# A state-space scan on Trainium2: the first half's drive kept in PSUM instead of SBUF

**Profile.** The page is one execution under the profiler, slowest core; times in us unless marked ns, Lnnn a source line. Parts: engine busy times, 40 slices in busy tenths (PEclk is TensorE's granted clock), DMA queues, the critical chain, the costliest instruction groups (busy, mean ns, idle before and its releaser), DMA issues.

```text
span 859.0 us, 12720 instructions
## 1 busy us (share of the span) xinstructions
PE 616.2 (72%) x3732; PEld 457.2 (53%) x3738; DVE 643.3 (75%) x1174; ACT 442.0 (51%) x932; POOL 384.0 (45%) x285
## 2 busy tenths in 40 slices
PE   6744055765747887789999999999549666777660
PEld 3221022222233444568989989989438556666550
DVE  3699999999789999859878787897796544554200
ACT  3471024224446887587777777777614333333330
POOL 1223864544206888531101010100036888878872
PEclk9878579779778999899999999999858998988885
DMA  9200000000500000000000000001256877778754
GB/s 282 94 0 0 0 0 0 0 0 0 204 1 0 1 0 1 0 1 1 2 1 2 1 0 0 1 2 37 60 158 157 186 162 159 182 154 183 169 89 68
DMA packets 48953, 50.65 MB, mean 59 GB/s; under 512 B 6690, under 2 KB 45970, under 8 KB 48274
## 3 DMA queue, kind: packets, MB, share of 16 engines
q1 hardware_dynamic: 36482, 33.44, 13.2%
q0 software_dynamic: 12432, 16.74, 11.0%
HBM read 39.59 MB, written 12.71 MB: 61 GB/s over the span
## 4 chain that ended last, share of the span: by engine, by line
PE 30%; DVE 28%; issue 19%; POOL 9%; DMA 7%; ACT 2%; SPq 2%; DVEq 0%; POOLq 0%; ACTq 0%
PE bank L857 5%; PE bank L840 5%; PE bank L687 4%; PE bank L879 4%; PE bank L893 4%; POOL xe L569 3%; DVE scan_mem L1515 2%; POOL out L573 2%; PE bank L867 2%; DMA other_sums<-ye,token_idx 2%; DMA xe<-row_table,token_idx 2%; DVE k_ms L1612 2%; POOL other_sums L573 2%; DMA out<-ye,token_idx 2%; PE bank L1017 2%
## 5 line engine op out<-in xcount | busy, mean ns | idle before, releaser
L687 PE MATMUL bank<-scan_mem,ident 128*128 128x512 f32 x128 | 80.5, 764 | 56.4 <-DVE scan_mem L1515 56.4
L555 POOL TENSOR_TENSOR q_rstd<-q_ms,neg_half 128x4 f32<-128x4 f32 x32 | 34.6, 1090 | 162.6 <-ACT prob L1239 151.3
L1889 DVE TENSOR_TENSOR act_h<-act_g,bank 96x128 f32<-96x128 f32 x64 | 18.1, 282 | 99.3 <-ACT act_g L1349 99.3
L1508 DVE TENSOR_TENSOR_SCAN scan_mem<-scan_mem 128x1024 f32<-128x1024 f32 x32 | 88.2, 2795 | 2.2 <-ACT scan_mem L1114 0.2
L569 POOL DMA_INDIRECT xe<-row_table,token_idx x64 | 63.2, 987 | 38.2 <-DVE token_idx L1884 19.3
L687 PEld LDWEIGHTS bank<-scan_mem,ident 128*128 128x128 f32 x128 | 29.2, 241 | 91.4 <-DVE scan_mem L1515 65.1
L1110 ACT COPY silu_z<-bank 128x1024 f32<-128x1024 f32 x16 | 16.2, 1011 | 119.8 <-PE bank L668 115.2
L1873 DVE TENSOR_TENSOR one_hot<-bank,place 128x1024 bf16<-128x1024 f32 x64 | 77.0, 1215 | 1.1 <-PE bank L996 1.0
L492 POOL TENSOR_TENSOR scan_mem<-scan_mem,silu_z 128x1024 f32<-128x1024 f32 x16 | 38.8, 2423 | 75.7 <-DVE scan_mem L1508 55.4
L1239 ACT ACTIVATE prob<-bank,s_shift,q_rstd 128x256 f32<-128x256 f32 x128 | 71.7, 569 | 0.2
L1006 PE MATMUL bank<-ident,xe 128*128 128x128 f32 x128 | 34.2, 353 | 45.8 <-DMA xe<-row_table,token_idx 45.4
(11 more groups left out here) (256 smaller groups left out, 1987.8 us busy)
## 6 DMA issues: line engine op xcount, KB each, us to landing
gate_w<-in_L_ffn_gate_proj SPq DMA_DIRECT2D x16, 384.0 KB
up_w<-in_L_ffn_up_proj SPq DMA_DIRECT2D x16, 384.0 KB
down_w<-in_L_ffn_down_proj SPq DMA_DIRECT2D x16, 384.0 KB
scan_mem<-in_L_xattn_Wo SPq DMA_DIRECT2D x1, 2048.0 KB, 10.9
w_mem<-in_L_xattn_Wq SPq DMA_DIRECT2D x1, 2048.0 KB, 10.6
scan_mem<-in_L_xattn_Wv SPq DMA_DIRECT2D x1, 1024.0 KB, 5.1
resid<-in_x SPq DMA_DIRECT2D x1, 1024.0 KB, 7.5
w_mem<-in_L_ffn_w_gate SPq DMA_DIRECT2D x1, 1024.0 KB, 10.0
```

Of the source, the lines that this page charges most:

```text
L687: last = pe.matmul(bank[:, 4 + 2 * et + h, :], ident[:], read[:, par, et, h * HALF:(h + 1) * HALF], start=False, stop=end, skip_group_chec ...
L1508: dve.tensor_tensor_scan(state[:, et, :], decay[:, par, et, :], drive[:, et, :], 0.0, ALU.mult, ALU.add).then_inc(scanned, 1)
```

**Starting point.**

| What | Value |
|---|---|
| Time, median of 3 runs (lowest to highest) | 860.3 us (858.86 to 861.03) |
| Span of the profiled execution | 859.0 us |
| TensorE busy | 616.2 us (72%) |
| VectorE busy | 643.3 us (75%) |
| ScalarE busy | 442.0 us (51%) |
| GpSimd busy | 384.0 us (45%) |
| VectorE busy from 126 to 200 us (within the states) | 72.83 us of 74 |

**Computes.**

```python
def _ssm_forward(hidden_states, z, ...):        # b = 4, 256 channels e, l = 256 steps, 16 states n
    u = silu(conv(in_proj_w @ hidden_states) + conv_b)
    x_dbl = einsum('ke,bel->bkl', x_proj_w, u)
    dt_lo, Bm, Cm = x_dbl[:, :DR], x_dbl[:, DR:DR + DS], x_dbl[:, DR + DS:]
    delta = softplus(einsum('er,brl->bel', dt_proj_w, dt_lo) + dt_proj_b)
    A = -exp(A_log)
    def step(state, xs):                        # along l
        d_t, B_t, C_t, u_t = xs
        dA = exp(d_t[..., None] * A)
        state = state * dA + (d_t * u_t)[..., None] * B_t[:, None, :]
        return state, einsum('ben,bn->be', state, C_t)
    _, ys = scan(step, state0, xs)
    y = (moveaxis(ys, 0, -1) + D * u) * silu(z)
```

**Change tried.** The first half's drive is written over the spread of B in PSUM (`b_all`) instead of to SBUF, and the first half's scan reads it from there. TensorE now writes the next spread of B once the first half's scan is done, where it waited for the first half's drive and for ScalarE's copy before. The second half's drive stays in SBUF, with GpSimd.

```diff
@@ TensorE: states
                     more = not (end and par == 1)
                     if more:
-                        pe.wait_ge(drive_ready, n + 1)
-                        pe.wait_ge(b_copied, n + 1)
+                        pe.wait_ge(scanned, ET * n + 1)
                         spread(n + 1, 0)
                     pe.wait_ge(read_ready, ET * n + 1)
                     add_read(par, 0, not more)
@@ VectorE: states
                     dve.wait_ge(b_copied, n + 1)
-                    dve.tensor_tensor(drive[:, 0, :], du[:, 0, :], b_all, ALU.mult).then_inc(drive_ready, 1)
+                    dve.tensor_tensor(b_all, du[:, 0, :], b_all, ALU.mult).then_inc(drive_ready, 1)
                     for et in range(ET):
                         dve.wait_ge((drive_ready, side_drive_ready)[et], n + 1)
                         dve.wait_ge(decay_ready, ET * n + et + 1)
-                        dve.tensor_tensor_scan(state[:, et, :], decay[:, par, et, :], drive[:, et, :], 0.0, ALU.mult,
-                                               ALU.add).then_inc(scanned, 1)
+                        dve.tensor_tensor_scan(state[:, et, :], decay[:, par, et, :], (b_all, drive[:, 1, :])[et], 0.0,
+                                               ALU.mult, ALU.add).then_inc(scanned, 1)
```

**After the run.** Change in run time: -1.6%.

| | Before | After |
|---|---|---|
| Time, median (lowest to highest) | 859.58 us (857.93 to 861.03, 4 runs) | 845.77 us (844.01 to 848.08, 4 runs) |
| Ratio, 95% interval | | 0.9841 [0.9823, 0.986] |
| Span of the profiled execution | 859.0 us | 842.3 us |
| VectorE busy | 643.3 us | 627.7 us |
| VectorE busy from 126 to 200 us (within the states) | 72.83 us of 74 | 72.76 us of 74 |

The change makes the kernel 13.8 us faster, between 12.0 and 15.2 us by the interval. In the two profiled executions nearly the whole difference of 16.7 us lies in the states: 176.53 - 160.08 = 16.45 us, and the 622.6 us behind them are the same. Of the 2.9 us by which this is more than the difference of the medians, 1.8 come from the execution profiled after, which was the fastest of its four (844.01 us against the median of 845.77). VectorE is as full as before; it does the same work in less time.

A forecast was written before the change was run, and what follows sets the result against it. The prediction took VectorE to bound the kernel while the sixteen states are worked through. Its terms summed as 860.3 - 12.5 + 0.5 = 848.3 us, 8 in 10 between 844.5 and 854.

The forecast's parts named there:

- That VectorE bounds the states, and that a saved microsecond there reaches the end: In the sixteen states: VectorE runs without a gap and TensorE, ScalarE and GpSimd wait for it, so time saved reaches the end.
- That the drive shows what the scan would do: First scan: reading its drive from PSUM, it loses nothing beside GpSimd, as the drive, with one PSUM operand, keeps its 1.21 us.
- The size of the first scans' loss: In the 32 scans: 16.7 us lost beside GpSimd, three quarters of it, 12.5 us, counted as the first scans' and saved.
- The 0.5 us for the drive's write to PSUM: First half's drive: writing it to PSUM instead of SBUF takes back 0.5 us of the gain, an estimate.
- That the next state's spread of B, moved behind the first scan, and its copy would be hidden: Between states: spread and ScalarE's copy, 1.90 us, are covered by the second scan alone, 2.2 us, with the reads following.
- The sum, 848.3 us: Whole kernel: 860.3 us less 12.5 for the first scans plus 0.5 for the drive's write gives 848.3 us.

**Why the prediction was right, and where it was off.**

The main cause: before the change VectorE's scans read both inputs, drive and decay, from SBUF and stood still while GpSimd ran an operation on SBUF. With the drive read from PSUM the first scan of each state no longer waits. The 32 scans took 89.4 us before and 73.8 us after, and VectorE was the bound throughout the sixteen states, so nearly all of it reached the end: 859.58 us became 845.77 us. Four runs tie the gain to this wait and not to the rest of the change. With the new order of the work alone, the drive still in SBUF, the kernel took 859.39 us. With the scan's output in PSUM but both inputs in SBUF it took 860.83 us. With the drive in SBUF and eight of GpSimd's operations cut from 1,024 to 32 columns it took 849.6 us, while the same cut in the changed kernel gave 843.26 us: what the shorter operations save before is hardly there after.

The loss can be read from the trace before, state by state. Each row takes a state's two scans, a pair that met one GpSimd operation on the timeline; the overlap is from the start of the first scan to that operation's end, and the loss is the pair's time over the 4.47 us of the undisturbed pair:

| First scan starts | GpSimd's operation ends | Overlap | The pair took | Loss |
|---|---|---|---|---|
| 106.98 | 107.48 | 0.50 | 4.83 | 0.36 |
| 153.31 | 154.11 | 0.80 | 5.12 | 0.65 |
| 126.07 | 127.29 | 1.22 | 5.56 | 1.09 |
| 179.92 | 182.03 | 2.11 | 6.44 | 1.97 |
| 61.37 | 63.57 | 2.20 | 6.53 | 2.06 |

The loss is the overlap less 0.13 to 0.15 us in every row. The scan is not slowed: it does no work until GpSimd is done. The wait goes the other way as well. In the timeline before, where GpSimd's second operation in a row came while a scan was at work:

```profile
114.20 1.92 POOL L481 TENSOR_TENSOR w_magic<-w_mem,w_pow 128x1024 bf16<-128x1024 f32 x1
...
116.07 4.34 POOL L470 TENSOR_TENSOR w_mem<-w_mem,w_magic 128x1024 f32<-128x1024 f32 x1
...
115.32 7.23 DVE L1508 TENSOR_TENSOR_SCAN scan_mem<-scan_mem 128x1024 f32<-128x1024 f32 x2
...
118.19 4.37 DVE L1508 TENSOR_TENSOR_SCAN scan_mem<-scan_mem 128x1024 f32<-128x1024 f32 x1
```

The first scan waits for the first operation (to 116.12), the second operation then waits for the scan and takes 4.34 us in place of 2.34, and the second scan (the last line, which is the later of the pair) waits until that ends at 120.41: turns, each a whole instruction long. After the change the second operation takes 2.34 us, and only the second scan, still with both inputs in SBUF, waits for its rest:

```profile
113.56 2.34 POOL L470 TENSOR_TENSOR w_mem<-w_mem,w_magic 128x1024 f32<-128x1024 f32 x1
...
112.68 2.29 DVE L1507 TENSOR_TENSOR_SCAN scan_mem<-scan_mem,bank 128x1024 f32<-128x1024 f32 x1
114.88 3.16 DVE L1507 TENSOR_TENSOR_SCAN scan_mem<-scan_mem 128x1024 f32<-128x1024 f32 x1
```

The Trainium skill, "SBUF — State Buffer", section "Who interferes with whom", states that a VectorE instruction with two SBUF inputs contends with a GpSimd instruction that reads SBUF, that with at most one such input it does not (outside the two-port modes), and that the ports they contend for are an exclusive lock. The traces agree: the loss is the overlap less 0.13 to 0.15 us in all five rows above, and the scans with one input in PSUM took 2.285 to 2.287 us under GpSimd's operations.

The steps of the prediction:

- That VectorE bounds the states, and that a saved microsecond there reaches the end: right. VectorE was busy 72.76 of 74 us after as it was 72.83 before, and the 622.6 us behind the states did not change.
- That the drive shows what the scan would do: right. The old drive, with one input in PSUM, took its 1.21 us under GpSimd, and the new scan takes 2.29 us under it. (The GpSimd operation of that state, which the prediction called a multiply, is the subtraction that takes the rounding constant off; additions, scale-backs and GpSimd's drives hold the scans up alike.)
- The size of the first scans' loss, counted as three quarters of 16.7 us, 12.5 us: too small. The scans gave back 15.6 us in the profiles. Three quarters was a guess from one state. In the trace before the second scans took 2.26 or 2.27 us in all states but one, where one took 4.37; so of the 16.7 us only 2.1 were theirs, and about 14.5, seven eighths, were the first scans'. Of the second scans' 2.1 us another 1.1 or so went with their cause, as the first scan no longer pushes a GpSimd operation back into the second: 16 x (2.324 - 2.267) = 0.9 us is left on the second scans.
- The 0.5 us for the drive's write to PSUM: too large. The drive's median went from 1.208 to 1.221 us, 0.2 us over sixteen states.
- That the next state's spread of B, moved behind the first scan, and its copy would be hidden: right in this kernel. The copy ended 2.5 us before the next drive began in the state at 184 us. TensorE now waits for the scan before ten of the spreads (37.6 us in all by the trace), which costs nothing as VectorE never waits for it there.
- The sum, 848.3 us, lay 2.5 us above the measured 845.77 us. 0.7 of it is the starting point, 860.3 us, the median of three runs, where four give 859.58; 1.8 is the gain, forecast as 12.0 us and measured as 13.8, for which the mis-sized first term is more than enough. The profiled pair differs by 16.7 us: 1.8 of the 2.9 us between that and the medians is that the execution profiled after was the fastest of its four, and the rest I can't place; runs of the changed kernel lie 4 us apart.

**What to carry to other kernels.**

Where an engine is the bound and its instruction has two inputs in SBUF, look at what GpSimd does at the same moment: in the rows by line such a wait is hidden in the instruction's own length, so compare the longest with the shortest of one form (here 4.37 against 2.26 us). If one input is a product of something already in PSUM, writing the product over it costs next to nothing (1.22 against 1.21 us here) and takes the wait away; moving the output does not (860.83 us). The price is that the bank is held until the reader is done, so check that what refills it has work to hide behind, here a second scan and two reads.

**What I had not expected of the hardware.**

GpSimd waits for the scan as well, and how long its own operation is then decides what the next scan loses. In the state at 115 us of the kernel before, GpSimd's operation came while the first scan was at work and waited for its end. As a whole operation it took 4.34 us in place of 2.34, and the second scan behind it took 4.37 us, 2.1 us more than undisturbed. Cut to 32 columns, 0.25 us of work, it took 2.24 us at the same place, nearly all of it waiting, and the second scan took 2.27 us and lost nothing. So a GpSimd operation's length on the timeline does not say what it costs the scans: here 2.24 us cost nothing, and 1.92 us of a scale-back that ran into the start of a scan cost 0.66.
